# Cross-attention keys left in PSUM until VectorE normalizes them, with that product moved between the two maxima

### What does this kernel compute?

```python
x = x + _L0_xattn_ref(_layernorm(x, axis=-1), ctx_1024, ...)

def rmsnorm(x, w):
    var = jnp.mean(x * x, axis=-1, keepdims=True)
    return x * jax.lax.rsqrt(var + EPS) * w
...
q = rmsnorm(q, q_norm_w)
kx = rmsnorm(kx, k_norm_w)
kv = (context @ kv_y_w.T).reshape(B, M, 2, H, D).transpose(2, 0, 3, 1, 4)
ky, vy = (kv[0], kv[1])
ky = rmsnorm(ky, k_norm_w)
k = jnp.concatenate([kx, ky], axis=2)
v = jnp.concatenate([vx, vy], axis=2)
attn = jax.nn.softmax(jnp.einsum('bhnd,bhmd->bhnm', q, k) * scale, axis=-1)
out = jnp.einsum('bhnm,bhmd->bhnd', attn, v).transpose(0, 2, 1, 3).reshape(B, N, C)
return out @ proj_w.T + proj_b
```

### What does the change do?

DVE's key product (`norm_k`) reads the keys from PSUM in place of the copy in SBUF; the copy on ACT, its buffer and its semaphore `k_kept` are gone. PE, which waited for `k_kept` before it wrote to `x_ps_x` again, waits for `k`, the signal of the key product. In DVE's program `norm_k` stands right behind the first maximum of the step, ahead of the copy of `pT` and of the second maximum; before, it stood behind both and behind `keep_values`.

```diff
--- before.py
+++ after.py
@@ -815,7 +815,7 @@
     def tile_of(what, t):
         return what[:, t, :] if isinstance(t, int) else what[:, bass.ds(t, 1), :]
 
-    S = signals(nc, "x", f"k_made:{BT} k_squared:{BT} k_kept:{BT} kss:{BT} k_log:{BT} k_root:{BT} k:{BT} v_made:{BT} v:{BT} "
+    S = signals(nc, "x", f"k_made:{BT} k_squared:{BT} kss:{BT} k_log:{BT} k_root:{BT} k:{BT} v_made:{BT} v:{BT} "
                 f"kx_in:{BT} scored:{BT} maxed:{UN} exped:{UN} kept:{UN} turned:{UN} pT:{UN} mixed:{BT} "
                 "stats mean log rstd normed xT_turned xT qk_made qk_squared qk_kept qkss qk_log qk_root qkn own_q "
                 "q_wide own_made own_kept vx px_turned pxT mixed_all inv maskinv last_scaled spread spread_last masked halved "
@@ -826,7 +826,7 @@
             return ctx.enter_context(nc.sbuf_tensor(f"x_{name}", [P, *shape], FP32))
 
         ctxT = sb("ctxT", 2, BT, M)
-        kT, kraw, kraw2, klog, kroot = sb("kT", 2, KEYS), sb("k1", 2, M), sb("k2", 2, M), sb("klog", 2, M), sb("kroot", 2, M)
+        kT, kraw2, klog, kroot = sb("kT", 2, KEYS), sb("k2", 2, M), sb("klog", 2, M), sb("kroot", 2, M)
         v = sb("v", BT, MC, D)
         stats, mean, rstd, logv = sb("stats", 6), sb("mean", 2), sb("rstd", 1), sb("logv", 1)
         xn, xT = sb("xn", D), sb("xT", D)
@@ -949,8 +949,8 @@
                     ctx_wait(pe, t, s)
                 if spare:
                     pe.wait_ge(S[spare[0]].sem, S[spare[0]].upto(spare[1]))
-                if S["k_kept"].given(t, b):
-                    pe.wait_ge(S["k_kept"].sem, S["k_kept"].upto(t, b))
+                if S["k"].given(t, b):
+                    pe.wait_ge(S["k"].sem, S["k"].upto(t, b))
                 pe.matmul(ps_x[:, 0:M], w("c_k"), ctxT[:, s, b, :], start=True, stop=True)\
                     .then_inc(S["k_made"].sem, 1)
 
@@ -971,7 +971,8 @@
                 mm.then_inc(S["v_made"].sem, 1)
 
             def x_free(t, b):
-                pe.wait_ge(S["k_kept"].sem, S["k_kept"].upto(t, b + 1))
+                if S["k"].given(t, b + 1):
+                    pe.wait_ge(S["k"].sem, S["k"].upto(t, b + 1))
 
             def y_free(t, b):
                 pe.wait_ge(S["v"].sem, S["v"].upto(t, b + 1))
@@ -1101,11 +1102,6 @@
                 act.wait_ge(S["k_made"].sem, S["k_made"].upto(t, b + 1))
                 act.activation(kraw2[:, b % 2, :], ps_x[:, 0:M], ACT.Square).then_inc(S["k_squared"].sem, 1)
 
-            def keep_k(t, s, b):
-                if S["k"].given(t, b - 1):
-                    act.wait_ge(S["k"].sem, S["k"].upto(t, b - 1))
-                act.activation(kraw[:, b % 2, :], ps_x[:, 0:M], ACT.Copy).then_inc(S["k_kept"].sem, 1)
-
             def log(t, s, b):
                 act.wait_ge(S["kss"].sem, S["kss"].upto(t, b + 1))
                 if S["k"].given(t, b - 1):
@@ -1152,12 +1148,10 @@
                 own_logs(0)
                 own_root(0)
                 square(0, 0, 0)
-                keep_k(0, 0, 0)
                 log(0, 0, 0)
                 root(0, 0, 0)
                 keep_own_values(0, 0)
                 square(0, 0, 1)
-                keep_k(0, 0, 1)
 
             def tile(t, s, prev=True, before=True, nxt=True, more=True):
                 n = 1 - s
@@ -1176,7 +1170,6 @@
                     exp(t, s, 2 * b + 1)
                     if two:
                         square(*two)
-                        keep_k(*two)
                     if b == 2 and nxt:
                         own_root(t + 1)
                     if b == 2 and more:
@@ -1356,7 +1349,7 @@
                 dve.wait_ge(S["k_root"].sem, S["k_root"].upto(t, b + 1))
                 if S["scored"].given(t, b - 1):
                     dve.wait_ge(S["scored"].sem, S["scored"].upto(t, b - 1))
-                dve.scalar_tensor_tensor(kT[:, b % 2, 0:M], kraw[:, b % 2, :], col("x_kn"), kroot[:, b % 2, :],
+                dve.scalar_tensor_tensor(kT[:, b % 2, 0:M], ps_x[:, 0:M], col("x_kn"), kroot[:, b % 2, :],
                                          ALU.mult, ALU.mult).then_inc(S["k"].sem, 1)
 
             def keep_values(t, s, b):
@@ -1439,6 +1432,8 @@
                     if b == 1 and prev:
                         keep_own_head(t - 1)
                     maximum(t, s, 2 * b)
+                    if one:
+                        norm_k(*one)
                     if b:
                         keep_pT(t, s, 2 * b - 1)
                     elif prev:
@@ -1454,8 +1449,6 @@
                         with_bias(t - 1)
                     if b == 0 and prev:
                         invert(t - 1, n)
-                    if one:
-                        norm_k(*one)
                     if b == 1 and more:
                         moments(t + 2)
                     if b == 2 and prev:
```

### Where does the old version spend its time?

How to read it: one execution, slowest core, us unless ns; L and a number is a source line. 1 busy time by engine, 2 the same in 40 slices (tenths; PEclk the granted TensorE clock), 3 DMA queues, 4 the chain that set the end, 5 groups by cost and what they waited for, 6 DMA issues and landing times. The chain is left out here.

```text
span 3305.5 us, 85854 instructions
## 1 busy us (share of the span) xinstructions
PE 2689.1 (81%) x28352; PEld 2171.6 (66%) x28352; DVE 2159.1 (65%) x5990; ACT 1585.7 (48%) x4669; POOL 1629.5 (49%) x2714
## 2 busy tenths in 40 slices
PE   7999999997666049969999999999996776677595
PEld 4666666665555049957777777777785665555474
DVE  5777777775898426646767676676665555676444
ACT  5666666664555013323344444443344555665242
POOL 3555555552677730037777777776752221232442
PEclk9999999997887569979999999999998898888797
DMA  2000000000111546641111111110100002000123
GB/s 93 26 19 25 20 24 25 19 20 2 44 50 50 205 117 174 172 118 34 36 30 36 29 36 35 30 36 28 35 20 1 2 0 84 15 18 16 48 60 105
DMA packets 156941, 160.16 MB, mean 48 GB/s; under 512 B 22704, under 2 KB 135728, under 8 KB 155952
## 3 DMA queue, kind: packets, MB, share of 16 engines
q1 hardware_dynamic: 85376, 79.95, 8.3%
q0 software_dynamic: 20736, 42.64, 4.3%
q10 hardware_dynamic: 50608, 34.75, 3.3%
HBM read 103.56 MB, written 53.69 MB: 48 GB/s over the span
## 5 line engine op out<-in xcount | busy, mean ns | idle before, releaser
L1944 POOL DMA_INDIRECT y_picked<-f_ys,idy x256 | 246.2, 962 | 309.4 <-POOLq L98 267.2
L1811 ACT ACTIVATE y_prob<-y_ps_s,y_mx 128x514 f32<-128x514 f32 x256 | 176.5, 690 | 452.9 <-DVE y_mx L2019 452.9
L2332 POOL DMA_INDIRECT f_xs<-acc,f_idx x256 | 265.2, 1036 | 131.6 <-issue 80.7
L1096 ACT ACTIVATE x_prob<-x_ps_s,x_mx 128x289 f32<-128x289 f32 x512 | 253.0, 502 | 97.7 <-DVE x_mx L1339 97.2
L1625 PEld LDWEIGHTS y_ps_o<-y_v,y_pT 128*128 128x128 f32 x2048 | 251.2, 193 | 60.2 <-issue 42.6
L1625 PE MATMUL y_ps_o<-y_v,y_pT 128*128 128x64 f32 x2048 | 274.5, 277 | 10.8 <-DVE y_om L2112 9.5
L1339 DVE TENSOR_REDUCE x_mx<-x_ps_s 128x2 f32<-128x578 f32 x256 | 192.5, 752 | 56.5 <-PE x_ps_s L899 56.5
L1819 ACT ACTIVATE y_pT<-y_ps_t 128x512 f32<-128x512 f32 x256 | 152.8, 597 | 141.8 <-PE y_ps_t L1611 141.6
L2019 DVE TENSOR_REDUCE y_mx<-y_ps_s 128x1 f32<-128x514 f32 x256 | 175.8, 687 | 66.4 <-PE y_ps_s L1597 64.5
L1346 DVE COPY x_pT<-x_ps_t 128x512 f32<-128x512 f32 x256 | 175.1, 684 | 46.9 <-PE x_ps_t L913 46.9
L1894 POOL TENSOR_TENSOR y_ka<-y_ka,y_ka_sin 128x257 f32<-128x257 f32 x128 | 139.3, 1088 | 132.2 <-DVE y_ka_sin L2029 132.2
(11 more groups left out here) (495 smaller groups left out, 8426.6 us busy)
## 6 DMA issues: line engine op xcount, KB each, us to landing
fe_xg<-f_xs SPq DMA_DIRECT2D x320, 64.0 KB, 2.1
f_ys<-fe_yk ACTq DMA_DIRECT2D x160, 128.0 KB, 2.3
x_ctxT<-ctx_dram SPq DMA_DIRECT2D x32, 514.0 KB, 3.5
y_ctxT<-ctx_dram SPq DMA_DIRECT2D x32, 514.0 KB, 3.5
f_weights<-w_one_dram ACTq DMA_DIRECT2D x1, 10240.0 KB, 30.0
ge_xg<-g_xs SPq DMA_DIRECT2D x72, 66.0 KB, 1.9
f_xs<-acc,f_idx POOLq DMA_INDIRECT x256
y_picked<-f_ys,idy POOLq DMA_INDIRECT x256, 2.5
```

The source lines that it names most:

```text
L1096: ins = act.activation(prob[:, p, g, :], ps_s[:, gg, 0:KEYS], ACT.Exp, bias=mx[:, p, g:g + 1], accum_out=den[:, s, b, gg:gg + 1])
L1811: ins = act.activation(prob[:, p, :, :], ps_s[:, 2 * p:2 * p + 2, 0:M], ACT.Exp, bias=mx[:, p:p + 1], accum_out=den[:, s, b, p:p + 1])
L1944: pool.indirect_dma_start(out=picked[:, t % 2, k * D:(k + 1) * D], out_offset=None, in_=ys, in_offset=bass.IndirectOffsetOnAxis(ap=idy[:, ...
L2332: pool.indirect_dma_start(out=self.xs, out_offset=bass.IndirectOffsetOnAxis(ap=self.idx[:, t, k:k + 1], axis=0), in_=row, in_offset=None). ...
```

### What were the times without the change?

| | before |
|---|---|
| median of 3 runs | 3298.24 us (3288.48 to 3307.39) |
| the profiled execution's own time | 3307.39 us |
| its span in the profile | 3305.5 us |
| first cross-attention (from 25 to 770 us of the span) | 745 us |
| PE busy there | 683.99 us |
| DVE busy there | 548.02 us |
| ACT busy there | 502.33 us |
| POOL busy there | 392.53 us |
| granted PE clock there | 1.00 |

### What happened to the run time?

Change in run time: +0.94%.

| | before | after |
|---|---|---|
| median | 3298.15 us (3288.48 to 3307.39, 4 runs) | 3327.31 us (3325.69 to 3334.83, 4 runs) |
| ratio | | 1.0094, interval 1.0074 to 1.0114 |
| span of the profiled execution | 3305.5 us | 3332.6 us |
| key product on DVE, first and last start | 24.9 and 761.5 us | 24.8 and 795.6 us |

The account below looks back on a forecast made before the run. A program-order chain, not a full engine, was taken to bound the first cross-attention; 0.45 us at b=1 and b=3, 0.2 at b=2, 0.15 at b=0 made 1.25 us x 32 tiles = 40 us: 3338 us, range 3306 to 3368.

Parts of the forecast that it names:

- a chain in program order: First cross-attention, once a batch: scores, two maxima, second exponentials, square of the keys, their sums, next scores; 23.3 us a tile.
- The copy taken off ScalarE gives nothing: ScalarE, first cross-attention: 128 copies of 0.39 us removed ahead of a logarithm already waiting 1.1 us a batch; no gain.
- The product costs 0.45 us in full: Batches b=1 and b=3: the key product between the maxima delays second maximum, second exponentials and square by 0.45 us each batch.
- b = 0 is delayed by 0.15 us: Batch b=0: TensorE, filled with mixing, already keeps VectorE waiting 1.3 us, so only 0.15 us of delay remains.
- b = 2 is delayed by 0.2 us: Batch b=2: VectorE has 2.15 us of waiting; delay enters only through the logarithm ahead of the keys, 0.2 us.
- Sum over 32 tiles: First cross-attention: the four batches' delays make 1.25 us a tile, times 32 tiles 40 us, so 3338 us.
- The strongest way to the other side: VectorE's key product takes 0.45 us reading PSUM; if VectorE's load sets the turn, 20 us saved, 3278 us; faster: chance 0.08.

### Why was the prediction right in its cause and high in its size?

The main cause: the key product's new place in VectorE's program, between the two maxima of a step. With only this moved, and the copy on ScalarE and its semaphore left as they were, the kernel took 3329.4 us against 3294.6 us, ratio 1.0102 (1.0077 to 1.0127), and a tile 24.28 us against 23.22. The full change takes 24.26 us a tile and 3327.3 us against 3298.2 us, ratio 1.0094 (1.0074 to 1.0114). The order alone costs as much as the full change. In three of the four steps of a tile it does so in the same way in both: 0.89 us a tile with the order alone and 0.86 with the full change. In b = 2 both lose 0.18 to 0.19 us, but by two ways, as said below.

The prediction was 3338 us, 40 us slower; the kernel came out 29 us slower. Point by point (steps measured from scores to scores, over 31 tiles):

- *No engine is full; a chain in program order goes around once a step.* Right. The chain is scores, two maxima, the second exponentials, the square, the key sums, the next scores. In a step b = 1 the copy of pT (the transposed probabilities), which stands between the product and the second maximum, came 0.39 us later after the change, the second exponentials 0.40 us and the key sums 0.40 us, each counted from the logarithm's start, although VectorE's product itself had become shorter.
- *The copy taken off ScalarE gives nothing.* Right. Without the copy the old kernel took 3292.5 us against 3294.6 us, ratio 0.9994 (0.9981 to 1.0008), and ScalarE's wait ahead of its logarithm grew from 133.9 to 170.7 us. With the copy put back into the changed kernel a tile took 24.265 us against 24.262.
- *The product costs 0.45 us in full in steps b = 1 and b = 3.* Right mechanism, too large a term. The product lasts 0.47 us, but the next instruction on VectorE starts 0.39 us after it, and these steps grew by just that, 0.391 and 0.385 us. The prediction took nearly the duration where the distance from start to start counts. The two terms come to 0.78 us in place of 0.90.
- *b = 0 is delayed by 0.15 us, since TensorE's mixing products take up most of it.* Right way, too large: 0.083 us.
- *b = 2 is delayed by 0.2 us: TensorE is held out of the PSUM tile of the keys until the product has read it, and the keys come behind the logarithm of the own products.* Right in way and size: 0.188 us, and counted from the scores both this logarithm and the keys come 0.18 us later. The equal growth with only the product moved, 0.180 us although TensorE did not wait for the product, has another cause: with both tensors in SBUF the product took 0.73 us beside work of GpSimd, pT came late, and the mixing products that stand ahead of the keys on TensorE waited for it. With the product moved, its source still in SBUF and TensorE waiting for it, b = 2 grew by 0.432 us.
- *Sum over 32 tiles.* The tile grew by 1.05 us in place of 1.25, which is 33.5 us over 32 tiles in place of 40; the last product came 34.1 us later. The remaining 4 to 5 us down to the 29.2 us of the medians are no term of the kernel: the kernel before ran from 3288.5 to 3307.4 us, and against its median of 13 runs, 3294.6 us, the loss is 32.7 us.
- *The strongest way to the other side: the product gets shorter in PSUM, and VectorE's load sets the turn.* Half of it came true. The mean fell from 611 to 476 ns, and the longest from 1066 to 487 ns, but the kernel became slower, so VectorE's load does not set the turn. With the product moved and TensorE's wait for it, but the source in SBUF, a tile took 24.53 us; reading PSUM made it 24.26, which is about what the wait had added to the move alone (24.28 to 24.53). What the source in PSUM would be worth without that wait, no run shows.

### What carries over to other kernels?

Where every engine waits a little and none is full, follow one item of work from engine to engine until it comes back, and price a moved instruction by whether it stands on that path: 128 products of 0.39 us start to start, moved onto it, cost 29 us (in full in two of the four steps, in part in the others), while 128 copies of 0.39 us, taken off an engine that waits for another one right behind them, brought nothing. A copy out of PSUM that looks superfluous also sets the buffer free early; without it the product had to come early in the step here. With the product one maximum and one copy later the kernel was 189 us slower instead of 29.

### What did the runs show of the hardware?

A VectorE product with both tensors in SBUF was stretched when a GpSimd instruction under way at its start had 0.24 us or more to go. In the kernel before its 128 instances took 392 to 1066 ns with a median of 477; moved between the maxima, still with both in SBUF, up to 779 ns; with one tensor in PSUM, at the same place and with the same neighbour on GpSimd, 474 to 487 ns. GpSimd's own 128x32 product beside it took 0.42 us against 0.24 us undisturbed. The stretched products lasted 0.53, 0.73 or 1.06 us, by the step, but nearly all of them ended 0.28 us after that GpSimd instruction: they look like a wait for its end, not like a slower rate. Where it had 0.12 us left, as in b = 2 of the kernel before, the product took its usual 0.48 us. The Trainium skill, SBUF — State Buffer, section Who interferes with whom, states that a VectorE instruction with two SBUF inputs contends with a GpSimd instruction that reads SBUF, and that one with at most one SBUF input, outside the 2-port modes, does not. The traces agree: no instance that read PSUM was stretched, not even the 31 in b = 2 of the changed kernel, beside GpSimd instructions that read SBUF, at 474 to 476 ns.

Successive VectorE instructions overlap in the records: the product lasts 0.47 us, and its successor starts 0.39 us after it. On the chain here the distance from start to start was the price, not the duration: steps b = 1 and b = 3 grew by 0.391 and 0.385 us.
